# Scatters in two streams, three norms interleaved with the products after them, and row loads ahead of weight loads

## What was changed

The scatters go in two streams, tiles 0 to 84 and 85 to 169, taken in turns; each waits only for the one before it in its own stream (when all edges lie in their bands of the sorted order, so that the tiles at hand never meet in a row of the table; otherwise each also waits for the other stream). All 170 are issued ahead of the bias. The norm gets two hooks. In the first of the three norms, TensorE does one block of the gather's first pass after each transposed block (`beside`). In the other two, TensorE does a block of the next product two blocks behind the transposes, and VectorE stores it (`follow`). So the matmuls share the eight banks of PSUM with the norm, which gets two banks where it had four. The product of the third layer is now stored by VectorE alone, and its split into bf16 parts comes after all ten stores. In the last norm the product v comes ahead of k. In the last layer's queue the store of a finished output block and the load of the x rows come ahead of the table rows and the mask.

```diff
-            def vector(dve):
+            def vector(dve, follow=None):
                 def inverse(i, part):
                     if part == 0:
                         dve.wait_ge(root, past + i + 1)
@@ -192,8 +192,13 @@
                     nc.vector.bn_aggr(mv[0:B, i, :], st[0:B, i, :]).then_inc(aggr, 1)
                     if i >= 1:
                         inverse(i - 1, 1)
+                    if follow and i >= ahead + 3:
+                        follow(dve, i - ahead - 3)
                 inverse(NB - 1, 0)
                 inverse(NB - 1, 1)
+                if follow:
+                    for i in range(NB - ahead - 3, NB):
+                        follow(dve, i)
...
-            def tensor(pe):
+            def tensor(pe, follow=None, beside=None):
                 def turn(i):
                     pe.wait_ge(done, past + i + 1)
                     if i >= banks:
@@ -226,11 +231,16 @@
                         last = nc.tensor.transpose(ps[:, bank0 + i % banks, k * B:(k + 1) * B],
                                                    hout[:, i, k * 128:(k + 1) * 128], ident[0:B, 0:B])
                     last.then_inc(turned, 1)
-                for i in range(NB + ahead):
+                for i in range(NB + ahead + 2):
                     if i < NB and produce:
                         produce(pe, i)
-                    if i >= ahead:
+                    if ahead <= i < NB + ahead:
                         turn(i - ahead)
+                        if beside:
+                            beside(pe, i - ahead)
+                    if follow and i >= ahead + 2:
+                        pe.wait_ge(stored, past + i - ahead - 1)
+                        follow(pe, i - ahead - 2)
...
-            def pe_(pe, many, packed=None):
+            def block_of_first_pass(pe, i):
+                for u in groups[0]:
+                    m, c0, cn = MC[u]
+                    nc.tensor.matmul(ps[:, u % 8, 0:cn], upper(source[:, i, m * 128:(m + 1) * 128]),
+                                     upper(counts[:, i, c0:c0 + cn]), start=(i == 0), stop=False)
+
+            def pe_(pe, many, packed=None, begun=False):
                 def run(count_parts):
                     for g, group in enumerate(groups):
                         passes = [(part, cpart) for part in range(3) for cpart in count_parts]
                         for n, (part, cpart) in enumerate(passes):
+                            if begun and g == 0 and n == 0:
+                                continue
...
-        s_scat = sem("weights_scattered")
-
-        def scatter(pool, first, last):
-
-            for t in range(first, last):
-                if t == 0:
-                    pool.wait_ge(s_fill, 16 * FILL_DMAS)
-                    pool.wait_ge(s_wsum, BATCHES)
-                    pool.wait_ge(e0, 4)
-                else:
-                    pool.wait_ge(s_scat, 16 * t)
+        s_scat = [sem(f"weights_scattered{j}") for j in range(2)]
+        STREAM = TILES // 2
+
+        def scatter(pool, in_bands):
+
+            for n in range(TILES):
+                k, stream = divmod(n, 2)
+                t = stream * STREAM + k
+                if k:
+                    pool.wait_ge(s_scat[stream], 16 * k)
+                if not in_bands and n:
+                    pool.wait_ge(s_scat[1 - stream], 16 * (k + stream))
                 pool.indirect_dma_start(table, bass.IndirectOffsetOnAxis(ap=widx[:, t:t + 1], axis=0), wsum[:, t, :],
-                                        None, compute_op=ALU.add).then_inc(s_scat, 16)
+                                        None, compute_op=ALU.add).then_inc(s_scat[stream], 16)
...
-        EARLY_SCATTERS = 90
-
         def count_gpsimd(pool):
-            scatter(pool, 0, EARLY_SCATTERS)
+            pool.wait_ge(s_outside, 5)
+            found = pool.value_load(outside)
+            pool.wait_ge(s_fill, 16 * FILL_DMAS)
+            pool.wait_ge(s_wsum, BATCHES)
+            pool.wait_ge(e0, 4)
+            with pool.If(found < 1):
+                scatter(pool, True)
+            with pool.Else():
+                scatter(pool, False)
...
-        def turned_block(source):
+        def turned_block(source, banks=4, first=0):
             def produce_into(signal, emptied):
                 def produce(pe, i):
-                    if i >= 4:
-                        pe.wait_ge(emptied, i - 3)
+                    if i >= banks:
+                        pe.wait_ge(emptied, i - banks + 1)
                     for k in range(KT):
-                        last = nc.tensor.transpose(ps[0:B, i % 4, k * 128:(k + 1) * 128],
+                        last = nc.tensor.transpose(ps[0:B, first + i % banks, k * 128:(k + 1) * 128],
                                                    source[:, k, i * B:(i + 1) * B], ident)
                     last.then_inc(signal, 1)
                 return produce
...
         ln1_v, ln1_s, ln1_pe, ln1_done, h1_turned = norm_and_turn(
-            "ln1", xn, hn, add_bank(s_x1p, s_x1, xn, xld, reloaded=True), turned_block(aT)(s_x1p, s_x1))
+            "ln1", xn, hn, add_bank(s_x1p, s_x1, xn, xld, reloaded=True, banks=2, first=4),
+            turned_block(aT, banks=2, first=4)(s_x1p, s_x1), turn_banks=(6, 2))
...
-            scatter(pool, EARLY_SCATTERS, TILES)
         def sage1_tensor(pe):
             pe.wait_ge(s_bn0a, 1)
             pe.wait_ge(s_bn0d, KT - 1)
-            ln1_pe(pe)
+            ln1_pe(pe, beside=g1[4])
             pe.wait_ge(s_x1, NB)
             pe.wait_ge(*h1_turned)
             found = pe.value_load(many[0:1, :], min_val=0, max_val=EDGES)
-            g1[0](pe, found, s_pack)
+            g1[0](pe, found, s_pack, begun=True)
...
-            "ln2", xn, hn, add_bank(s_x2p, s_x2, xn, xn), produce_x2, ahead=2)
+            "ln2", xn, hn, add_bank(s_x2p, s_x2, xn, xn, banks=2), produce_x2, ahead=2, turn_banks=(2, 2))
...
         def store_scaled(e, u, bank):
-            if e == "a":
-                return nc.scalar.activation(vn[:, u, :], bank, ACT.Copy, scale=dinv[:, u:u + 1])
-            return nc.vector.tensor_scalar(vn[:, u, :], bank, dinv[:, u:u + 1], None, ALU.mult)
-
-        rest3 = [hn[:, i, :] for i in range(NB)]
-        sp3 = split("xw", vn, rest3)
-        xw = products("xw", natural_units((w[1], hT)), store_scaled, "ad", banks=4)
+            return nc.vector.tensor_scalar(hn[:, u, :], bank, dinv[:, u:u + 1], None, ALU.mult)
+
+        rest3 = [vn[:, i, :] for i in range(NB)]
+        sp3 = split("xw", hn, rest3)
+        xw = products("xw", natural_units((w[1], hT)), store_scaled, "d", banks=4, first_bank=4)
...
         def x2_tensor(pe):
             pe.wait_ge(s_wl[2], 16)
             pe.wait_ge(s_wr2, 16)
+            pe.wait_ge(s_w2, 16)
             pe.wait_ge(g2[3], 12)
-            ln2_pe(pe)
-            pe.wait_ge(s_w2, 16)
-            pe.wait_ge(s_x2, NB)
-            pe.wait_ge(*h2_turned)
-            xw[0](pe)
+            ln2_pe(pe, lambda pe, j: xw[0](pe, only=j))
         def x2_scalar(act):
             ln2_s(act)
-            xw[1](act)
         def x2_vector(dve):
             dve.wait_ge(s_b2add, NB)
-            ln2_v(dve)
-
             found = dve.value_load(many[0:1, :], min_val=0, max_val=EDGES)
             with dve.If(found < MANY):
                 for i in range(NB):
@@ -1331,15 +1350,12 @@
                     own = lower_half(counts[:, i, i * B:(i + 1) * B])
                     nc.vector.tensor_tensor(own, own, ident[0:B, 0:B], ALU.add)
-            xw_ready, xw_done = xw[4], xw[3]
+            ln2_v(dve, lambda dve, j: xw[2](dve, only=j))
+            dve.wait_ge(xw[3]["d"], NB)
             for u in range(NB):
-                if u % 2:
-                    dve.wait_ge(xw_ready, u + 1)
-                    store_scaled("d", u, ps[0:B, u % 4, :]).then_inc(xw_done["d"], 1)
-                dve.wait_ge(xw_done["d" if u % 2 else "a"], u // 2 + 1)
-                if u == 0:
-                    dve.wait_ge(*h2_turned)
                 sp3[0](dve, u)
+            dve.wait_ge(*h2_turned)
+            for u in range(NB):
                 sp3[1](dve, u)
...
-            "ln3", xn, hn, add_bank(s_x3p, s_x3, xn, xn), turned_block(aT)(s_x3p, s_x3))
+            "ln3", xn, hn, add_bank(s_x3p, s_x3, xn, xn, banks=2), turned_block(aT, banks=2)(s_x3p, s_x3), turn_banks=(2, 2))
...
         def qkv3_tensor(pe):
             pe.wait_ge(s_res, KT)
-            ln3_pe(pe)
-            for q in s_w3:
-                pe.wait_ge(q, 16)
+            pe.wait_ge(s_w3[2], 16)
+            ln3_pe(pe, lambda pe, j: v3[0](pe, only=j))
+            pe.wait_ge(s_w3[1], 16)
             pe.wait_ge(s_x3, NB)
             pe.wait_ge(*h3_turned)
             k3[0](pe)
-            v3[0](pe)
+            pe.wait_ge(s_w3[0], 16)
             for e, q in k3[3].items():
                 pe.wait_ge(q, 6)
             q3[0](pe)
...
         def qkv3_vector(dve):
```

(54 more changed lines are left out.)

## The program it belongs to

```python
def reference(x, src, dst, edge_attr_8, ...):
    edge_index = jnp.stack([src, dst])
    h = jnp.maximum(_layernorm(x, axis=-1), 0.0)
    x = x + _L0_gnn_ref(h, ...)   # attention over edges, 8 heads, then a batch norm
    h = jnp.maximum(_layernorm(x, axis=-1), 0.0)
    x = x + _L1_gnn_ref(h, ...)   # two mean-aggregating convolutions:
        # mean = segment_sum(x[src], dst) / max(cnt, 1); mean @ Wl.T + x @ Wr.T + b
    h = jnp.maximum(_layernorm(x, axis=-1), 0.0)
    x = x + _L2_gnn_ref(h, ...)   # xw = h @ W.T; out = sum over edges of dinv*dinv*xw; batch norm; gelu; + h
    h = jnp.maximum(_layernorm(x, axis=-1), 0.0)
    x = x + _L3_gnn_ref(h, edge_index, edge_attr_8, ...)
        # q, k, v = h @ Wq + bq, ...; logits = q[rows] . k[cols] * scale + att_bias
        # softmax over the edges of a row; y = sum of att * v[cols]; y @ Wo + bo
    return x
```

## Baseline

| what | before |
|---|---|
| time, median of 3 runs | 1431.11 us (1424.3 to 1431.81) |
| the profiled execution's own time, and its span | 1423.87 us, 1422.0 us |
| TensorE (PE) busy in matmuls | 1306.8 us, 92% |
| VectorE (DVE), ScalarE (ACT), GpSimd (POOL) busy | 851.2, 518.2, 536.5 us |
| bias added to x on GpSimd (L1164), first and last start | 631.5, 640.9 us |
| mask made on VectorE (L1234), first and last start | 642.9, 666.9 us |
| granted TensorE clock 520 to 528, 820 to 830, 957 to 966 us | 0.64, 0.70, 0.69 |
| granted clock 528 to 536, 830 to 840, 966 to 976 us | 1.00, 1.00, 1.00 |
| last layer's attention, 1068 to 1422 us: PE and DVE busy | 332.9, 278.9 of 354 us |

### Profiler output for the unedited kernel

The page is one execution under the profiler, slowest core; times in us unless marked ns, Lnnn a source line. Parts: engine busy times, 40 slices in busy tenths (PEclk is TensorE's granted clock), DMA queues, the critical chain, the costliest instruction groups (busy, mean ns, idle before and its releaser), DMA issues. The chain is left out here.

```text
span 1422.0 us, 19818 instructions
## 1 busy us (share of the span) xinstructions
PE 1306.8 (92%) x8064; PEld 732.4 (52%) x8064; DVE 851.2 (60%) x1417; ACT 518.2 (36%) x882; POOL 536.5 (38%) x244
## 2 busy tenths in 40 slices
PE   5999979999999679998999999959998999999998
PEld 3656753332323255554444444545445777767775
DVE  6898867878787794003412243371117878888885
ACT  5117863434344340011001211161015656665664
POOL 0000000455555455563455553545204444444443
PEclk9999999999999979999999999979999999999999
DMA  7579999211100311102211113111708687787740
GB/s 209 193 236 328 328 333 323 41 3 2 2 3 2 87 14 2 3 2 89 61 3 2 2 2 105 3 3 2 189 33 203 135 183 170 178 183 175 176 106 23
DMA packets 103925, 147.07 MB, mean 103 GB/s; under 512 B 72985, under 2 KB 73615, under 8 KB 101297
## 3 DMA queue, kind: packets, MB, share of 16 engines
q1 hardware_dynamic: 32911, 144.35, 36.9%
q0 software_dynamic: 70720, 1.06, 5.0%
q10 hardware_dynamic: 195, 0.27, 0.1%
HBM read 86.24 MB, written 59.05 MB: 102 GB/s over the span
## 5 line engine op out<-in xcount | busy, mean ns | idle before, releaser
L654 POOL DMA_INDIRECT edge_weights<-mem x170 | 362.4, 2132 | 616.9 <-DMA edge_weights<-mem 616.7
L400 PE MATMUL ps<-mem 128*128 128x417 f32 (+2 forms) x816 | 319.5, 551 | 7.8 <-ACT mem L1437 2.6
L1562 POOL TENSOR_TENSOR mem<-mem 125x1250 f32<-125x1250 f32 x40 | 148.7, 3718 | 253.0 <-ACT mem L1654 253.0
L400 PEld LDWEIGHTS ps<-mem 128*128 128x128 f32 (+1 forms) x816 | 157.1, 194 | 156.7 <-issue 150.3
L469 PE MATMUL ps<-mem 125*128 125x417 bf16 (+1 forms) x1080 | 206.5, 353 | 7.0 <-ACT mem L206 2.1
L469 PEld LDWEIGHTS ps<-mem 125*128 125x128 bf16 x1080 | 105.8, 98 | 107.7 <-issue 12.8
L1654 ACT ACTIVATE mem<-mem 125x1250 f32<-125x1250 f32 x80 | 108.2, 1353 | 127.9 <-DVE mem L1698 127.8
L1698 DVE CUSTOM_DVE_ANT_0 mem<-ps,mem 125x1251 f32<-125x1251 f32 x80 | 113.6, 1458 | 40.8 <-PE ps L1574 33.6
L999 ACT ACTIVATE mem<-ps 125x834 f32<-125x834 f32 (+1 forms) x120 | 98.4, 862 | 100.5 <-PE ps L894 100.5
L1053 DVE TENSOR_TENSOR mem<-mem 125x834 f32<-125x834 f32 (+1 forms) x120 | 123.3, 1028 | 4.1
L894 PE MATMUL ps<-mem 64*125 64x417 f32 (+1 forms) x480 | 104.2, 546 | 11.4 <-issue 6.8
(11 more groups left out here) (161 smaller groups left out, 1295.8 us busy)
## 6 DMA issues: line engine op xcount, KB each, us to landing
edge_weights<-mem SPq DMA_DIRECT2D x12, 4072.0 KB, 44.2
mem<-edge_weights SPq DMA_DIRECT2D x10, 4375.0 KB
mem<-edge_keys_row SPq DMA_DIRECT2D x10, 1062.5 KB, 5.6
mem<-edge_weights SPq DMA_DIRECT2D x10, 507.8 KB
mem<-in_x SPq DMA_DIRECT2D x10, 448.0 KB
edge_masks<-mem SPq DMA_DIRECT2D x10, 305.2 KB
mem<-edge_masks SPq DMA_DIRECT2D x10, 273.4 KB
edge_weights<-mem POOLq DMA_INDIRECT x170, 3.6
```

The source lines that it names most:

```text
L400: last = nc.tensor.matmul(bank(u)[:, 0:right.shape[-1]], left, right, start=(j == 0), stop=(j == len(pairs) - 1))
L654: pool.indirect_dma_start(table, bass.IndirectOffsetOnAxis(ap=widx[:, t:t + 1], axis=0), wsum[:, t, :], None, compute_op=ALU.add).then_inc ...
L1562: nc.gpsimd.tensor_tensor(p, p, weights[i % 2][:, :, 2 * pr + 1], ALU.mult).then_inc(s_wp, 1)
```

## A guess before measuring

TensorE sets the time almost everywhere, busy 1306.8 of 1422.0 us, so only its waits and the slower clock can be won. 2 + 18 + 5 - 2 + 6, about 29 us, from 1431.11 us gives 1402 us, range 1386 to 1420 us.

## On the chip

Run time went up by 1.5%.

The changed kernel is slower: 1447.78 us median (four runs, 1445.54 to 1448.96) against 1429.97 us (1424.3 to 1431.81), ratio 1.0154 with a 95% interval of 1.0123 to 1.0185. On another chip the same pair gave 1442.87 against 1424.45 us, ratio 1.0155 (1.011 to 1.020).

A forecast was written before the change was run, and what follows sets the result against it.

The forecast's parts named there:

- Scatters: GpSimd's 170 scatters, two in flight: about 2.2 us each, some 375 us, ending near 625 instead of 991 us.
- a bias within 15 us of its old start: GpSimd's bias, now behind all 170 scatters, with VectorE's mask waiting: 4 us won to 10 us lost, likeliest 2 us won.
- The way to a slower kernel: Streams not overlapping in the queue: scatters end near 915 us, bias, mask, second convolution wait, near 1680 us; slower overall 0.07.
- Norms: Three norm stages: interleaved matmuls fill TensorE's waits, 18 us, clock 5 us won, less 2 us wait for the split.
- 18 us of TensorE's waits filled: Norm stages: interleaved matmuls fill transposes' 15.1 us wait for ScalarE and hand-overs to the product, 1 to 2 us each.
- a higher clock: Behind each norm, granted clock 0.64 to 0.70 for 8 to 10 us cost about 3 us; 5 us in all won.
- a new wait for the split: First gather may wait some 2 us for its split, which VectorE finishes later relative to TensorE.
- earlier scatters win nothing: Ending the scatters earlier alone wins nothing, since nothing on TensorE waits for the last scatter.
- Last layer: Rows x loaded first: of VectorE's 19.3 us and TensorE's 8.2 us waits, 6 us won; table rows have slack.

## Looking back

### Why the prediction was wrong

Forecast was 1402 us, as 29 us won; measured were 1447.78 against 1429.97 us, 18 us lost. **The main cause is the place of the bias: it moved from behind 90 scatters to behind all 170, so it began at 681.9 instead of 631.5 us, and through VectorE's masks TensorE stood still for 54.5 us instead of 3.9 us in the transposes of the second convolution.** With the bias put back behind 90 scatters, both streams and all else kept, that wait was gone and the kernel took 1401.0 us on a chip where the kernel before took 1451.7 us. With the two streams and all 170 scatters ahead of the bias as the only change to the kernel before, the wait was 64.9 us and the kernel took 1477.3 us on that same chip.

- **Scatters, the step that failed.** The prediction put 2.2 us on a scatter in two streams, 375 us for all 170, and from that a bias within 15 us of its old start, for 2 us won. Measured were 2.54 us and 430.9 us, and the bias began 50.4 us late. The streams did overlap, and the chain from bias over masks to transposes was named rightly; the cost of one scatter was sized too low. An issue takes 1.99 us as a median, but the profile before had a mean of 2132 ns, which makes 362 us alone. Behind nearly every issue stand 0.30 us more, 48 us in all, that couldn't be seen before, since each gap there ended with a landing about 1.9 us later; and ten scatters still waited for a landing, 18.5 us in all. The chain had no slack (3.9 us of waiting already), so a late bias is paid in full: 50.4 us later start, 50.6 us more wait.
- **The way to a slower kernel** that the prediction named was two streams that don't overlap, at 1680 us. The loss came through the same chain, but from overlapping streams at a rate 15% off, and I gave that no chance of its own.
- **Norms, forecast at 21 us won:** 18 us of TensorE's waits filled, 5 us from a higher clock, less 2 us of a new wait for the split of the norm's result into bf16 parts. The three stages became 4.6, 7.5 and 11.6 us shorter, 23.7 us in all, but the sum is near by luck, as both large terms were mis-sized and cancel. TensorE's idle time fell by 10.3 us only, of which 2.6 us is a wait of the q product that the earlier scatters ended; in the first norm it did not fall at all, and the transposes' waits for ScalarE over the three norms went from 15.1 to 9.4 us. The other 13.4 us is the same matmuls being busy for less time, where 5 us had been counted: the granted clock just behind the three norms was 1.00 where it had been 0.64, 0.70 and 0.69, which accounts for most of it. The new wait for the split was 1.4 us.
- **That earlier scatters win nothing, "since nothing on TensorE waits for the last scatter",** was off by 2.6 us in the kernel before already. SyncE's queue loads the first table rows behind the last scatter and saves x behind these, and the store of the last layer's q product waited for that, with TensorE behind it:

```profile
ACT mem L1437 <- DMA x_saved<-mem: 49.6, 1, 49.6
...
PE ps L400 <- ACT mem L1437: 2.6, 1, 2.6
```

With the norms interleaved and the old single stream of scatters the kernel took 1450.6 us on the chip with 1451.7 us for the kernel before, no better than it: the last scatter started at 1014.9 us, and TensorE waited 19.8 us at the q product. There the norms' gain came through only with two streams. Saving x ahead of the table rows might do it too; no run tried it.

- **Last layer, forecast at 6 us won, measured 2.1 us** in its stage (3.5 us between the first and last masked scores on a second chip). VectorE's wait of 19.3 us for the x rows went, and 23.4 us of waiting for masks in eight blocks came, where 5.5 us in one had been. The mask is issued no later than before, but VectorE now comes to it before it lands. With the masks ahead of the table rows that wait fell to 4.6 us and the stage became 6.2 us shorter, so the expected gain was there and stood one transfer further on.

### What to carry to other kernels

When work moves ahead of something that others wait for, multiply its unit cost by its count and set the end against that thing's slack: a few tenths of a us on 170 transfers are 50 us here. The unit cost of back-to-back issues can't be read in full from a trace in which each waits for a landing: take the mean duration and not the median, and leave room for a gap between two instructions, which was 0.30 us here. Check a forecast term by term, as a sum that comes out can hide two terms that don't. When a wait for one transfer is removed, look for the next in the same queue that the engine then reaches too early.

### What the runs showed of the hardware

Indirect adds of 125 rows, one waited for before the next, came every 3.9 us in a quiet stretch; two in flight on separate semaphores came every 2.29 us (1.99 us of issue and 0.30 us between), though each landed 3.7 us after its issue; over all 170 the mean was 2.54 us. The zeroing of the table ran later on one chip than on the others: the first scatter, which waits for it, came 11 to 15 us later in all four kernels run there (263.0 to 264.8 against 250.3 to 251.9 us), and the last of the transfers that zero the table was issued at 213.5 to 215.6 us against 205.3 to 208.3 us. After a stop of 54.5 us TensorE's granted clock was 0.50 and 0.56 for 9 us before it was 1.00 again, and the matmuls of that stage were busy 75.4 us, where without the stop they were 71.8 us.
